# Mixture-of-experts kernel: each expert's ten token tiles split 4, 3, 3 in place of 4, 4, 2

**Profile.** One profiled execution on the slowest core, in us unless ns is written; L12 is line 12 of the kernel. 1 busy time (PEld: TensorE's weight loads), 2 busy tenths in 40 slices (PEclk: granted clock), 3 DMA queues, 4 the chain that ended last, 5 costly groups with the idle time before them and its releaser, 6 DMA issues. The chain is left out here.

```text
span 884.7 us, 17041 instructions
## 1 busy us (share of the span) xinstructions
PE 778.0 (88%) x6124; PEld 647.8 (73%) x6124; DVE 568.7 (64%) x1265; ACT 481.9 (54%) x772; POOL 385.4 (44%) x342
## 2 busy tenths in 40 slices
PE   2779999999999977467799999997999989999992
PEld 2656777777777644356677899996988878988892
DVE  4566788888887863586887622334667657666752
ACT  4237777777777664347243444444655545555551
POOL 5543323333234100566234577760246345446355
PEclk9669999999999999689899999999999999999997
DMA  6988988999877500299000123224362553542201
GB/s 158 140 111 121 120 122 115 119 122 123 117 104 95 75 5 1 86 258 246 3 25 24 34 78 125 83 79 140 67 132 52 124 127 53 132 105 77 73 12 19
DMA packets 84182, 84.11 MB, mean 95 GB/s; under 512 B 14909, under 2 KB 80982, under 8 KB 83088
## 3 DMA queue, kind: packets, MB, share of 16 engines
q1 hardware_dynamic: 69520, 73.28, 43.6%
q0 software_dynamic: 14592, 9.88, 6.5%
HBM read 32.70 MB, written 33.88 MB: 75 GB/s over the span
## 5 line engine op out<-in xcount | busy, mean ns | idle before, releaser
L1491 POOL DMA_INDIRECT out_dram<-y_w,tok x80 | 127.2, 1590 | 157.9 <-DVE y_w L1602 131.3
L498 DVE TENSOR_REDUCE row_max<-bankM 128x4 f32<-128x1024 f32 x128 | 156.9, 1226 | 59.9 <-PE bankM L616 57.2
L401 ACT ACTIVATE probs<-bankS 128x1024 f32<-128x1024 f32 x128 | 131.4, 1027 | 77.5 <-PE bankS L629 77.3
L1532 ACT ACTIVATE e_h_hi<-e_bank_h,fc_b 128x512 fp32r<-128x512 f32 (+1 forms) x96 | 59.3, 618 | 111.0 <-PE e_bank_h L1634 110.8
L1042 ACT ACTIVATE h_parts<-bank_t,sh_b 128x512 fp32r<-128x512 f32 x64 | 44.0, 688 | 112.6 <-PE bank_t L1253 112.6
L1612 DVE TENSOR_TENSOR e_h_lo<-e_h_f,e_h_hi 128x512 fp32r<-128x512 f32 (+1 forms) x96 | 56.9, 601 | 71.9 <-ACT e_h_f L1535 71.7
L1307 PE MATMUL acc<-sh_hi,h_parts 128*128 128x256 f32 x512 | 101.6, 282 | 0.0
L1679 PE MATMUL e_acc<-fc_hi,e_h_hi 128*128 128x256 f32 x320 | 92.6, 289 | 5.0 <-DVE e_h_lo L1612 4.9
L1679 PE MATMUL e_acc<-fc_lo,e_h_hi 128*128 128x256 f32 x320 | 89.8, 281 | 0.0
L1679 PE MATMUL e_acc<-fc_hi,e_h_lo 128*128 128x256 f32 x320 | 89.8, 281 | 0.0
L1307 PEld LDWEIGHTS acc<-sh_hi,h_parts 128*128 128x128 f32 x512 | 83.3, 189 | 2.9
(11 more groups left out here) (236 smaller groups left out, 1994.8 us busy)
## 6 DMA issues: line engine op xcount, KB each, us to landing
slots_dram<-zero_row SPq DMA_DIRECT2D x1, 10400.0 KB, 45.6
k_st<-k_hi SPq DMA_DIRECT2D x64, 128.0 KB
q_st<-q_hi SPq DMA_DIRECT2D x64, 128.0 KB, 4.2
scratch<-in_fcT_dram SPq DMA_DIRECT2D x8, 1024.0 KB, 5.1
scratch<-slots_dram SPq DMA_DIRECT2D x8, 520.0 KB, 4.3
xe<-slots_dram SPq DMA_DIRECT2D x8, 520.0 KB, 4.4
x_res<-in_x_dram SPq DMA_DIRECT2D x16, 256.0 KB, 6.6
ctx_raw<-in_ctxT_dram SPq DMA_DIRECT2D x16, 256.0 KB, 6.9
```

What stands on the lines that cost most here:

```text
L401: act.activation(probs[:, at:at + 2], bankS[:, :, :, :], ACT.Exp, scale=float(DK) ** -0.5).then_inc(exp_done, 1)
L498: dve.tensor_reduce(row_max[:, :, :, pair].rearrange("r c p -> r p c"), bankM[:, :, :, :], AX_X, ALU.max).then_inc(m_free, 1)
L1491: pool.indirect_dma_start(out=dram["out"].rearrange("b s d -> (b s) d"), out_offset=bass.IndirectOffsetOnAxis(ap=tok[m % 3][:, j:j + 1], a ...
L1532: act.activation(h_hi[b][:, 0:cols], bank_h[j % 2][:, 0:cols], ACT.Gelu, bias=b1[m // CH][:, j:j + 1])
```

**Starting point.**

| what | value |
|---|---|
| measured time, median of 3 | 887.26 us |
| the profiled execution's own time | 886.78 us |
| its span in the trace | 884.7 us |
| TensorE busy | 778.0 us (88%) |
| VectorE busy | 568.7 us (64%) |
| ScalarE busy | 481.9 us (54%) |
| GpSimd busy | 385.4 us (44%) |
| mean granted TensorE clock | 0.954 of full speed |

**Computes.**

```python
B, T, C = (4, 512, 256)          # used here with N = 4096 tokens of 256 values
E, K = (8, 2)
EH, SH = (512, 1024)
...
cap = _capacity(N, K)            # 1280 slots for each expert
xe = xf[kept_tok]
h = jax.nn.gelu(jnp.einsum('ecd,ehd->ech', xe, fc1_w) + fc1_b[:, None, :], approximate=False)
oe = jnp.einsum('ech,edh->ecd', h, fc2_w) + fc2_b[:, None, :]
contrib = oe * kept_w[..., None]
y = jnp.zeros((N, Cx), x.dtype).at[kept_tok.reshape(-1)].add(contrib.reshape(-1, Cx))
```

**Patch.** The chunks of an expert become four, three and three tiles. Four places that worked on pairs of tiles (the turns, the two splits of the turned rows, and the adding of the bias) go through a new helper that lets the second pair hold one tile only. Nothing else changes: the buffers keep their sizes, and the number of matmuls of `down`, of turns and of indirect DMAs in an expert stays the same.

```diff
-    BATCHES = [(0, 4), (4, 4), (8, 2)]
+    BATCHES = [(0, 4), (4, 3), (7, 3)]
...
+        def halves(tiles):
+
+            return [(h, range(2 * h, min(2 * h + 2, tiles))) for h in range((tiles + 1) // 2)]
...
-                for half in range(tiles // 2):
-                    ins = act.activation(xeT_hi[m % 2][:, :, half * 2 * P:(half + 1) * 2 * P], bank_t[half][:, :, :], ACT.Identity)
+                for half, of in halves(tiles):
+                    ins = act.activation(xeT_hi[m % 2][:, :, of.start * P:of.stop * P], bank_t[half][:, :, 0:len(of) * P], ACT.Identity)
...
-                for half in range(tiles // 2):
-                    at = slice(half * 2 * P, (half + 1) * 2 * P)
-                    ins = dve.tensor_tensor(xeT_lo[m % 2][:, :, at], bank_t[half][:, :, :], xeT_hi[m % 2][:, :, at].bitcast(F32), ALU.subtract)
+                for half, of in halves(tiles):
+                    at = slice(of.start * P, of.stop * P)
+                    ins = dve.tensor_tensor(xeT_lo[m % 2][:, :, at], bank_t[half][:, :, 0:len(of) * P], xeT_hi[m % 2][:, :, at].bitcast(F32), ALU.subtract)
...
-                for i in range(tiles // 2):
-                    ins = dve.tensor_tensor(y[m % 2][:, 2 * i:2 * i + 2], acc[m % 2][i][:, :, :], b2_row[m // CH][:, None, :].to_broadcast([P, 2, D]), ALU.add)
+                for i, of in halves(tiles):
+                    ins = dve.tensor_tensor(y[m % 2][:, of.start:of.stop], acc[m % 2][i][:, 0:len(of), :], b2_row[m // CH][:, None, :].to_broadcast([P, len(of), D]), ALU.add)
...
-                for half in range(tiles // 2):
+                for half, of in halves(tiles):
                     for c in range(DCH):
-                        for j in range(2):
+                        for j in range(len(of)):
                             ins = pe.transpose(bank_t[half][:, c, j * P:(j + 1) * P], xe[m % 2][:, 2 * half + j, c * P:(c + 1) * P], ident[:, :])
```

**Effect.** The edit saved 0.53% of the run time.

The changed kernel took 885.64 us (median of 20 runs, 881.18 to 888.76). The kernel before, timed beside it, took 890.81 us (median of 20 runs). The ratio is 0.9947 with a 95% interval of 0.9933 to 0.9961: the change made the kernel 0.53% faster, about 4.7 us (0.0053 of 890.81).

What follows compares the result with a forecast made beforehand. The prediction took TensorE to bound the expert stage, its work unchanged and only its waiting changing. Terms of -5, +1, +5 and -3 us summed to minus 2 us, giving 885.0 us, range 879.5 to 891.

Steps and rivals of the forecast that it cites:

- the `h_lo` waits go: Two-tile chunk, now three tiles: TensorE's seven waits for VectorE's `h_lo`, up to 0.8 us, vanish; minus 5 us.
- the middle chunk gets a little tighter: Middle chunk, now three tiles: TensorE has about 1 us less to cover VectorE, which also splits weights; plus 1 us.
- the waits for rows get longer: Third chunk's rows, late in six experts: load grows from 260 to 390 KB, 0.8 us each; plus 5 us.
- the end gets shorter: GpSimd's last six adds: with three and three tiles, the first three are ready about 2.8 us earlier; minus 3 us.
- The other side: Load waits grow 1.5 us or more each, TensorE's granted clock drops behind them; about 892 us; slower had chance 0.28.

**Why the prediction was right in sum, and which of its terms were wrong.**

The prediction said: about 2 us faster, since the `h_lo` waits go (-5 us), the middle chunk gets a little tighter (+1 us), the waits for rows get longer (+5 us), and the end gets shorter (-3 us). The measured 0.53%, about 4.7 us, lies on that side and within the range of 879.5 to 891 us. It is about twice the forecast, though, and that 885.0 us lies so near to the measured 885.64 us is luck: the forecast was counted from 887.26 us, the median of three runs, and the kernel before took 890.81 us in twenty. Nor are the terms the right ones.

**The main cause.** The gain has two parts. First, the end: the last two chunks have three tiles each, so GpSimd's last six adds start sooner. From the last matmul to the end it is 14.3 us wherever the last expert is split 4, 3, 3 (three traces: 14.32, 14.33, 14.34) and 15.7 us wherever it is split 4, 4, 2 (four traces: 15.69 to 15.76), a gain of 1.4 us. Second, the long experts: under the old split each of three traces has an expert of 34.9 to 36.1 us where the others take about 31.7 us, because the third chunk's rows land late, TensorE waits 1.8 to 3.2 us for them, and behind that its granted clock is low for some microseconds. The low clock alone costs about 1.5 us each time: from the start of the turn behind the wait to the start of the sixth `up` matmul it is 4.6 us in all three, against 3.1 us in the other experts of this split. In two traces with the new split in these experts (the changed kernel, and one that keeps the old split in its last expert alone) none takes more than 32.11 us. With the rows issued ahead of the weights none of experts 2 to 7 takes more than 31.33 us under either split (one trace each), so the late rows are what makes the long ones.

Summed over experts 2 to 7 the old split takes 193.95 to 195.87 us and the new one 190.09 and 190.28 us, 4.6 us less in the mean. Over the whole expert stage, from the first `up` matmul to the last matmul, two traces with the old split throughout give 256.69 and 259.63 us, the changed kernel 254.48 us and the kernel with only its last expert old 254.66 us: 3.6 us less in the mean (the first and the last expert give 1 us back). With the end that makes 5.0 us, against 4.7 us measured.

Such sums of a few traces are rough: the two traced executions of the kernel before (886.78 and 887.29 us) were faster than its median, their first `up` matmul starting at 612.25 and 609.85 us, where the other six traces have 613.2 to 615.6 us. That the attention stage is alike in both kernels is taken from the unchanged code and was not timed by itself. Timed alone, the new split in the last expert gave a ratio of 0.9957 (0.9928 to 0.9986) and in the first seven 0.9970 (0.9944 to 0.9996); the intervals hold these two parts, but are too wide to check their sizes, and the first ratio, 3.8 us, is more than the 1.4 us that its trace shows at the end.

**A term that was put at nothing.** In the traces of the two kernels the forecast's terms come out at -3.0 us for `h_lo` in both chunks (4.9 to 1.9 us; forecast -4), +2.4 us for the rows (4.5 to 6.9 us; forecast +5) and -1.4 us at the end (forecast -3): -2.0 us in sum, as forecast, out of terms that were each off. What the prediction left out is that the longest wait for rows, 2.2 us, would become shorter and not longer, and that the low clock behind it, about 1.5 us, would go with it.

**"The h_lo wait goes, minus 5 us": wrong.** It moved. It left the two-tile chunk, as forecast, but came up in the middle chunk, which is a tile shorter and also splits the next weights. There it is hidden as long as TensorE waits about 1.1 us for rows at the turn just ahead, which gives VectorE time to catch up. In the first expert of the changed kernel, where TensorE waits for no rows, it shows: 0.7 us in the middle chunk. When the rows were loaded ahead of the weights, TensorE had no wait for rows any more, and the `h_lo` waits were 5.9 us under the old split and 5.8 us under the new one. An expert then took 31.1 to 31.3 us under either. So the +1 us for the middle chunk was the mis-sized term: without cover it is as large as the wait that was taken away.

**"The waits for rows get longer, plus 5 us": right for the usual expert, wrong in its price.** The usual wait grew from 0.4 us to 1.1 us, about as forecast (0.8 us for each). But this time is not added: it covers the `h_lo` wait. Under the old split the two waits stand in different chunks and add up; under the new one they stand behind one another in the same chunk, and TensorE pays little more than the longer one. Undisturbed experts take 31.6 to 32.2 us before and 31.5 to 31.9 us after.

**"Minus 3 us at the end": the direction was right, the size 1.4 us.** The prediction had the first three of the last six tiles ready about 2.8 us earlier, because more matmuls follow them and their `send` is shorter. But that chunk's `send` stands in VectorE's order behind `h_lo` of block 1, so it cannot start before 863.70 us, and GpSimd is still busy with the four tiles ahead until 866.03 us. The last six adds start at 866.75 us after (868.06 us before), which is 2.4 us ahead of the start of the last matmul (869.18 us) against 0.9 us (868.94 us): 1.5 us earlier.

```profile
868.94 0.28 PE L1679 MATMUL e_acc<-fc_hi,e_h_lo 128*128 128x256 f32 x1
868.06 1.55 POOL L1491 DMA_INDIRECT out_dram<-y_w,tok  x1 [1.94 <-DVE y_w L1602]
```

```profile
869.18 0.28 PE L1683 MATMUL e_acc<-fc_hi,e_h_lo 128*128 128x256 f32 x1
866.75 1.55 POOL L1495 DMA_INDIRECT out_dram<-y_w,tok  x1 [0.72 <-issue]
```

(The last matmul and the first of the last six adds, in the timeline of before and then of after.)

**The other side did not come.** The prediction named waits for rows that grow by 1.5 us or more with a lower clock behind them. The opposite happened: in these traces such waits belong to the old split. Under the new split the waits were 0.9 to 1.5 us, and the granted clock stayed at 1.00 in the four microseconds behind each of them.

**Two loads on one queue.** In the sixth expert the third chunk's rows landed 5.8 us after their issue with the weights ahead of them on the queue, and 3.3 us with the rows issued first. This agrees with the Trainium skill: "DMA: Bandwidth & Descriptors", section "Queues, rings and completion order", says that each DMA engine takes a queue's descriptors in ring order. But the queue is the smaller part of the cure. With the rows first they were issued 0.65 us after the expert's start and not 10.05 us, since they no longer stood behind a wait that goes with the weights, for VectorE's sum of the chunk before (`y_sum`). So some 9.4 us of the gain come from the earlier issue and 2.5 us from the shorter landing.

**Adds beside weights.** Where the weights were issued while GpSimd worked on an add, VectorE waited up to 6.0 us for that add to land. This fits the Trainium skill: "Trainium Kernel Development and Optimization", section "Key Constraints", says that DMAs issued from the sync engine and from GpSimd run on the same 16 DMA engines and interleave. That this sharing is what delays the add is argued, not shown.

**What stays open.** The long waits came in the fourth and the seventh expert, in three traces; how often they come in untraced executions is not known. In the fourth, the weights took 7.3 and 7.6 us to land in the two traces of the kernel before, against 5.6 and 5.7 us with the new split, and the last add of the middle chunk ends only about 0.2 us ahead of the weights in the old split, 2.9 us ahead in the new one. That fits a collision of adds and weights. But in a third trace of the old split the gap was as small and the weights took 5.7 us, and in two traces the seventh expert's rows were late with weights that took only 4.8 and 4.9 us. So the collision is argued, not shown, and why rows land late in just these two experts is not settled. Nor was the `h_lo` wait priced alone under the old split: with it taken away there the kernel took 905.39 us, because the weights were then issued before GpSimd had done the fourth add of the middle chunk, and VectorE waited 3.8 to 6.0 us in each of six experts to write its row numbers (`tok`).

**What to carry to other kernels.**

When a pipeline has two waits in one period, ask whether they stand in the same stretch: waits in different stretches add up, and one that follows another closely is mostly covered by it. So a wait that a change removes may come up again elsewhere, hidden until the wait in front of it is mended. A load that stands behind another in an engine's program also stands behind that one's wait: here the cheaper cure was to put the rows ahead of the weights in the sync engine's program, which took 0.9% off the old split without any new split. And look for the one period in six that is long: means over a stage hide it, and one trace may not show whether it is the rule.

**What was not expected of the hardware.**

A small change of VectorE's order, which was to free about 1 us in each expert, cost 15 us in all: as soon as the 1 MB of weights was issued before GpSimd had finished an indirect add, that add held VectorE for up to 6.0 us, where before it was at most 1.3 us. The granted clock of TensorE fell behind waits for rows of 1.83, 2.22 and 3.18 us (0.60, 0.57 and 0.63 in a stretch of four microseconds that follows) and stayed at 1.00 behind those of 1.57 us and less. The low clock cost about 1.5 us each time, so that a late load is paid for twice.
